# Relative-position attention: the raw band product computed on 128 instead of 256 columns a head

## What was changed

The table has 128 columns (embK[1..128] minus embK[0]) where it had 256, of which the right 128 were all embK[128] minus embK[0]. The product of a head has 128 columns, so the four heads of half a step share one bank and one `band_raw` stage; there are two such stages a step instead of four. ScalarE then writes the same 256 columns a head to `praw` in two instructions of 512 elements a partition: a copy of the 128 columns, and a copy of the last column, broadcast over 128. The column for embK[0], zero in the difference, is no longer in the table, so the skewed reads begin one element earlier. The stage stands at other slots of the timetable, and the bank is taken to be held for 0.8 instead of 0.6 slots.

```diff
-            for pair in range(2):
-                at(r0 - 16.5 + 3.5 * blk + 0.7 * pair, "band_raw", s, 2 * blk + pair)
+            at(r0 - 16.2 + 3.5 * blk, "band_raw", s, blk)
             at(r0 - 15 + 3.5 * blk, "band_write", s, blk)
             at(r0 - 9 + 4 * blk, "band_read", s, blk)
...
-HOLD = {..., "band_raw": 0.6, ...}
+HOLD = {..., "band_raw": 0.8, ...}
...
-        bandtab = sb("bandtab", [SPLIT, WIN], BF16)
+        bandtab = sb("bandtab", [SPLIT, P], BF16)
...
                 elif stage == "band_write":
-                    sp.wait_ge(praw_ready, n("praw_ready", "band_raw", s, 2 * blk + 1))
+                    sp.wait_ge(praw_ready, n("praw_ready", "band_raw", s, blk))
...
                     src = bs[v % 4]                                  # band_read
                     if tile_of(s):
-                        e.dma_start(band[i], bass.AP(src, P, [[BROW - 1, P], [P * BROW, HB], [1, WIN]])).then_inc(band_in[i], 16)
+                        e.dma_start(band[i], bass.AP(src, P - 1, [[BROW - 1, P], [P * BROW, HB], [1, WIN]])).then_inc(band_in[i], 16)
...
                 elif stage == "band_raw":                            # TensorE
-                    s, pair = k
+                    s, blk = k
                     i = s % QRING
                     pe.wait_ge(qs_in[i], q_loads(s))
                     pe.wait_ge(bandtab_ready, 1)
                     pe.wait_ge(*free)
-                    for j in range(2):
-                        mm = e.matmul(m[:, j * WIN:(j + 1) * WIN], qs[i][0:SPLIT, 2 * pair + j, :], bandtab[:],
+                    for j in range(HB):
+                        mm = e.matmul(m[:, j * P:(j + 1) * P], qs[i][0:SPLIT, HB * blk + j, :], bandtab[:],
                                       start=True, stop=True)
                     mm.then_inc(raw_summed, 1)
...
                 if stage == "tables":                                # VectorE, once
-                    then_step(e.tensor_scalar(bt_f[:, 0:P], embk6[:, 0:P], embk6[:, 0:1], None, ALU.subtract))
-                    then_step(e.tensor_scalar(bt_f[:, P:WIN], embk6[:, VOCAB - 1:VOCAB].broadcast_to([SPLIT, P]), embk6[:, 0:1], None,
-                                              ALU.subtract))
+                    then_step(e.tensor_scalar(bt_f, embk6[:, 1:VOCAB], embk6[:, 0:1], None, ALU.subtract))
...
                 elif stage == "band_raw":                            # ScalarE
-                    s, pair = k
-                    act.wait_ge(raw_summed, n("raw_summed", "band_raw", s, pair))
-                    v = 2 * s + pair // 2
+                    s, blk = k
+                    act.wait_ge(raw_summed, n("raw_summed", "band_raw", s, blk))
+                    v = 2 * s + blk
                     if s:
                         act.wait_ge(band_out[(v - 2) % 4], 16 * ((v - 2) // 4 + 1))
-                    e.activation(praw[:, 2 * pair:2 * pair + 2, :].rearrange("p h c -> p (h c)"), m[:], ACT.Copy).then_inc(praw_ready, 1)
+                    dst, src = praw[:, HB * blk:HB * blk + HB, :], m[:].rearrange("p (h c) -> p h c", h=HB)
+                    e.activation(dst[:, :, 0:P], src, ACT.Copy)
+                    e.activation(dst[:, :, P:WIN], src[:, :, P - 1:P].broadcast_to([P, HB, P]), ACT.Copy).then_inc(praw_ready, 1)
```

More of the change, by code:

```diff
@@ L216 @@
             "tail_wo": "lin_ready", "tail_ff": "lin_ready", "ternary": "threshold_ready"}
-HOLD = {"turn_x": 0.8, "project_q": 2.0, "project_k": 2.0, "far": 1.8, "project_v": 1.8, "band_raw": 0.6, "max_rows": 0.9,
+HOLD = {"turn_x": 0.8, "project_q": 2.0, "project_k": 2.0, "far": 1.8, "project_v": 1.8, "band_raw": 0.8, "max_rows": 0.9,
         "relative": 1.0, "relative_sum": 1.4, "out_norm": 1.5, "tail_attT": 0.6, "tail_x1T": 0.6, "tail_wo": 1.3,
@@ L541, in sync_program @@
                     if tile_of(s):
-                        e.dma_start(band[i], bass.AP(src, P, [[BROW - 1, P], [P * BROW, HB], [1, WIN]])).then_inc(band_in[i], 16)
+                        e.dma_start(band[i], bass.AP(src, P - 1, [[BROW - 1, P], [P * BROW, HB], [1, WIN]])).then_inc(band_in[i], 16)
                     else:
                         low, high = slice(0, HALF), slice(HALF, P)
-                        e.dma_start(band[i][low, :, 0:P], bass.AP(src, P, [[BROW - 1, HALF], [P * BROW, HB], [1, P]])).then_inc(band_in[i], 16)
+                        e.dma_start(band[i][low, :, 0:P], bass.AP(src, P - 1, [[BROW - 1, HALF], [P * BROW, HB], [1, P]])).then_inc(band_in[i], 16)
                         e.dma_start(band[i][low, :, P:WIN], bass.AP(src, 0, [[BROW, HALF], [P * BROW, HB], [1, P]])).then_inc(band_in[i], 16)
                         e.dma_start(band[i][high, :, 0:P], bass.AP(src, HALF * BROW, [[BROW, HALF], [P * BROW, HB], [1, P]])).then_inc(band_in[i], 16)
-                        e.dma_start(band[i][high, :, P:WIN], bass.AP(src, HALF * (BROW - 1) + 2 * P,
+                        e.dma_start(band[i][high, :, P:WIN], bass.AP(src, HALF * (BROW - 1) + 2 * P - 1,
                                                                      [[BROW - 1, HALF], [P * BROW, HB], [1, P]])).then_inc(band_in[i], 16)
@@ L859, in vector_program @@
                     dve.wait_ge(table_in, 16 * N_TABLE)
-                    bt_f, bt_p = x1[1][0:SPLIT, :], x1[0][0:SPLIT, :]
-                    bt_h = relout[0:SPLIT, 0:2].rearrange("p i t h c -> p (i t h c)").bitcast(BF16)
-                    then_step(e.tensor_scalar(bt_f[:, 0:P], embk6[:, 0:P], embk6[:, 0:1], None, ALU.subtract))
-                    then_step(e.tensor_scalar(bt_f[:, P:WIN], embk6[:, VOCAB - 1:VOCAB].broadcast_to([SPLIT, P]), embk6[:, 0:1], None,
-                                              ALU.subtract))
+                    bt_f, bt_p = x1[1][0:SPLIT, 0:P], x1[0][0:SPLIT, 0:P]
+                    bt_h = relout[0:SPLIT, 0].rearrange("p t h c -> p (t h c)").bitcast(BF16)
+                    then_step(e.tensor_scalar(bt_f, embk6[:, 1:VOCAB], embk6[:, 0:1], None, ALU.subtract))
                     for part in range(3):
```

## The program it belongs to

```python
def _rel_idx(seq_len):
    r = jnp.arange(seq_len)
    dist = r[None, :] - r[:, None]
    return jnp.clip(dist, -MRP, MRP) + MRP          # MRP = 64, so 129 values
idx = _rel_idx(seq_len)
rk = embK[idx]
rv = embV[idx]
...
logits = jnp.einsum('bhqd,bhkd->bhqk', q, k) + jnp.einsum('bhqd,qkd->bhqk', q, rk)
w = jax.nn.softmax(logits, axis=-1)
out = jnp.einsum('bhqk,bhkd->bhqd', w, v) + jnp.einsum('bhqk,qkd->bhqd', w, rv)
...
x = x + _layernorm(attn(_layernorm(x)))             # attn: the above, then @ Wo.T + bo
x = x + _layernorm(ternary_linear(_layernorm(x)))
```

## Where the time went without the edit

| | before |
|---|---|
| median of 3 runs | 2980.91 us |
| the profiled execution: its own time / its span | 2982.92 us / 2980.7 us |
| granted TensorE clock, mean | 0.978 |
| TensorE matmul busy | 2767.9 us (93%) |
| TensorE weight load busy | 2070.9 us (69%) |
| VectorE busy | 1912.6 us (64%) |
| ScalarE busy | 1547.0 us (52%) |
| GpSimd busy | 974.2 us (33%) |
| chain of waits that ended last | PE 73%, DVE 14%, issue 6%, ACT 5%, POOL 2%, DMA 1% |

### Its profile

The page is one execution under the profiler, slowest core; times in us unless marked ns, Lnnn a source line. Parts: engine busy times, 40 slices in busy tenths (PEclk is TensorE's granted clock), DMA queues, the critical chain, the costliest instruction groups (busy, mean ns, idle before and its releaser), DMA issues.

```text
span 2980.7 us, 109914 instructions
## 1 busy us (share of the span) xinstructions
PE 2767.9 (93%) x47074; PEld 2070.9 (69%) x47074; DVE 1912.6 (64%) x4964; ACT 1547.0 (52%) x2913; POOL 974.2 (33%) x2283
## 2 busy tenths in 40 slices
PE   5799999999999999999999999999999999999994
PEld 3477777677776777767776777767777677777772
DVE  6766567666675666755676556765567666676653
ACT  1355565455555555555555555545556455555650
POOL 4104323333334323343233332333323433331025
PEclk9799999999999999999999999999999999999996
DMA  7445644456454464445535555446554446454400
GB/s 204 150 139 165 161 140 134 116 150 171 124 147 131 139 161 128 132 140 154 160 113 137 160 144 155 116 118 169 159 148 118 124 144 176 123 144 141 121 22 19
DMA packets 602882, 409.49 MB, mean 137 GB/s; under 512 B 145690, under 2 KB 602266, under 8 KB 602266
## 3 DMA queue, kind: packets, MB, share of 16 engines
q1 hardware_dynamic: 602394, 402.46, 48.1%
HBM read 206.77 MB, written 194.90 MB: 135 GB/s over the span
## 4 chain that ended last, share of the span: by engine, by line
PE 73%; DVE 14%; issue 6%; ACT 5%; POOL 2%; DMA 1%; SPq 0%; DVEq 0%; POOLq 0%; ACTq 0%
PE oacc L716 15%; PE scores L655 14%; PE logitsT L678 13%; PE logitsT L683 6%; PE misc L734 5%; DVE maxes L954 5%; PE misc L785 4%; PE misc L615 4%; DVE junk L951 4%; PE misc L747 3%; PE misc L639 3%; ACT wxr L1101 2%; PE misc L629 2%; PE misc L759 1%; POOL rs L1134 1%
## 5 line engine op out<-in xcount | busy, mean ns | idle before, releaser
L951 DVE CUSTOM_DVE_ANT_1 junk<-scores,bands 128x512 bf16<-128x512 f32 x988 | 680.9, 689 | 839.1 <-PE scores L655 824.8
L678 PE MATMUL logitsT<-qs,ks 98*128 98x128 bf16 (+3 forms) x9088 | 990.9, 215 | 31.8 <-ACT wxr L1101 23.5
L1101 ACT ACTIVATE wxr<-logitsT 128x512 f32<-128x512 f32 x1024 | 595.2, 600 | 677.2 <-PE logitsT L678 674.5
L678 PEld LDWEIGHTS logitsT<-qs,ks 98*128 98x128 bf16 (+1 forms) x9088 | 678.7, 99 | 271.0 <-issue 101.8
L1101 ACT ACTIVATE wy<-logitsT 128x512 f32<-128x512 f32 x1024 | 587.0, 597 | 435.5 <-PE logitsT L678 425.5
L655 PE MATMUL scores<-ks,qs 101*128 101x256 bf16 (+10 forms) x4096 | 708.5, 291 | 62.4 <-DVE maxes L954 34.2
L954 DVE TENSOR_REDUCE maxes<-scores 128x1 f32<-128x512 f32 x1024 | 701.4, 685 | 5.9 <-PE scores L655 5.9
L655 PEld LDWEIGHTS scores<-ks,qs 96*128 96x128 bf16 (+3 forms) x4096 | 303.0, 99 | 239.7 <-DVE maxes L954 98.1
L683 PE MATMUL logitsT<-ident,bands 128*128 128x128 f32 x2048 | 468.1, 280 | 0.0
L1129 POOL TENSOR_SCALAR rs<-rs 128x1 int32<-128x1 int32 (+1 forms) x224 | 42.8, 191 | 1100.2 <-DVE rs L848 1098.0
L1081 ACT ACTIVATE praw<-misc 128x512 f32<-128x512 f32 x512 | 306.0, 599 | 56.9 <-PE misc L639 48.7
(11 more groups left out here) (115 smaller groups left out, 2499.3 us busy)
## 6 DMA issues: line engine op xcount, KB each, us to landing
bs<-praw SPq DMA_DIRECT2D x256, 512.0 KB, 3.9
bands<-bs SPq DMA_DIRECT2D x224, 512.0 KB, 4.4
ks<-kd SPq DMA_DIRECT2D x64, 384.0 KB, 5.1
qs<-qd SPq DMA_DIRECT2D x112, 192.0 KB
bands<-bs SPq DMA_DIRECT2D x128, 128.0 KB, 3.5
qd<-qparts SPq DMA_DIRECT2D x64, 192.0 KB, 3.0
kd<-kparts SPq DMA_DIRECT2D x64, 192.0 KB, 2.5
qd<-qparts SPq DMA_DIRECT2D x64, 128.0 KB, 2.6
```

What stands on the lines that cost most here:

```text
L678: mm = e.matmul(lt[:, c * P + q0:c * P + q1], kk[0:depth, h, kt * P:(kt + 1) * P], qs[i][0:depth, h, q0:q1], start=q0 == 0, stop=not near, ...
L951: e.tensor_tensor_reduce(junk[:], scores[:, 0:512].rearrange("p (a c) -> p a c", a=2), banded, 1.0, LOWEST, ALU.add, ALU.max, mx[:, h, 0:1 ...
L1101: e.activation(dst, src, ACT.Exp).then_inc(exp_ready, 1)
```

## Measured

Run time went down by 1.8%.

The changed kernel takes 2928.57 us (median of four runs, 2922.62 to 2930.35), beside 2980.86 us of the kernel before on the same chip: a ratio of 0.982, 95% interval 0.9803 to 0.9837, or 52.3 us less.

A forecast was written before the change was run, and what follows sets the result against it. The prediction took TensorE to bound the kernel in the steady stretch: 2980.9 us before, minus 56 us of band columns, plus 14 us taken back, gives 2939 us, range 2921 to 2970 us.

The forecast's parts named there:

- TensorE is the limit, so columns come off the end nearly one for one: Steady stretch: TensorE busy 576.9 of 600 us, little of it waiting, so removed columns should shorten the kernel nearly fully.
- 0.11 us for a matmul of 256 columns and 0.055 us for one of 128, so 56 us: Band matmuls on TensorE: 1024 before and after, each 0.055 us shorter, taking 56 us from TensorE.
- A quarter, 14 us, is taken back by late exponentials, other banks and less cover for VectorE: Back-to-back ScalarE copies, other misc banks and less matmul work hiding VectorE's row maxima were expected to return 14 us.
- Late exponentials may cost 77 us: TensorE waits in order for exponentials 0.6 us late; half of 154 us shows, giving 3002 us; slower had chance 0.07.

## Afterwards

### Why the prediction came out right, and where it was wrong

**The time and the direction were right, the reason only in part.** Forecast were 2939 us, in a range of 2921 to 2970; measured were 2928.6 us, 52.3 us less than before where 42 had been forecast.

**The main cause.** The gain has two parts of like size, and neither is the 56 us of columns arriving whole. "Waiting" is here what the distances between TensorE's matmul starts exceed their usual values by. Beside the kernel before, the columns shorten the usual distances by 54 to 59 us. But with the columns alone, in the old timetable, the kernel took 2962.4 us, 18.9 us less: its waiting grew by 32.9 us. With all of the change but the columns (one band stage for four heads, sharing one bank, at one place, and still 1024 columns for the four heads) it took 2953.4 us, 27.9 us less: its waiting shrank by 25.4 us. Together the two take the columns out and leave the waiting about as it was, and the whole is 52.3 us.

That the forecast lies near the measured time is in part luck: some 37 of the 56 us of columns don't arrive by themselves, and a gain of 28 us that was not forecast stands against that.

**How the placement does it.** At score matmuls of the third and seventh head of a step TensorE is ahead of VectorE and waits for it to free a bank of scores. In 28 of the 128 steps of the kernel before, one of the two band stages of a half step stood ahead of that wait and the other behind it. The one ahead was free, the one behind was paid for. The changed kernel puts the work of both ahead, with half the columns, so about the same 0.22 us fills the wait as before, and the stage behind is gone. At one such place the stretch up to the weighted sums took 2.71 us before, 2.59 with the columns alone and 2.26 in the changed kernel; it took 2.26 with the old column count at the new place too. At the new place the columns are worth nothing there, and the place is worth 0.45 us. Over the 28 places that is 11.9 to 12.6 us in the kernels with the new place and 128 or 256 columns. Moving the stages alone, with four stages and their own banks kept, gave 18.4 us of the 27.9. The other 10 or so come with the shared bank: with the stages only moved, the time from the preceding start into the matmuls that turn the attention's output (`out_norm`) was 80.6 us instead of 68.8, and the profile shows them waiting 15.0 us for ScalarE to copy a band bank out, which they don't in the changed kernel. That the sharing does it, and not the new bank plan or ScalarE's pair of copies that come with it, is argued and not shown.

**Step by step.**

- "TensorE is the limit, so columns come off the end nearly one for one": wrong as it stands. The 96% busy of the steady stretch hides waits of up to 0.2 us under the matmul rows. Alone the columns brought 18.9 of 56 us, on top of the moved stages 23.8 us, and on top of all the rest of the change 24.8 us. The whole change came near one for one, 52.3 us, only because its other parts gave 27.9 us.
- "0.11 us for a matmul of 256 columns and 0.055 us for one of 128, so 56 us": right as the work taken from TensorE. Inside a band stage they follow each other at 112 and 55 ns, and the usual distances fell by 58.8 us. The weight load doesn't set the distance at 128 columns; at 64 columns it fell to 28 ns. The Trainium skill, "TensorE: Matmul & The Clock Gate", section "Back-to-back issue gap", gives some 81 ns for a stream of pairs of weight load and matmul at 128 columns, and about 56 ns for an isolated matmul's gap. The trace shows 55 ns with a new weight for each matmul, so the second figure is the one that held; with 81 ns the columns would have given 1024 x (0.112 - 0.081) = 32 us, an estimate from that page's figure.
- "A quarter, 14 us, is taken back by late exponentials, other banks and less cover for VectorE": wrong in its parts. The less cover (less matmul work under which VectorE's row maxima hide) is real and larger than that: with the columns alone only 18.9 of 56 us arrived. The back-to-back copies and the other banks and places, taken for a cost, were a gain of 27.9 us with the column count kept. Over the whole change 3.7 us are missing from the 56 where 14 had been forecast. The prediction saw the new timetable only as a cost.
- "Late exponentials may cost 77 us": the mechanism is small here. A third ScalarE instruction of 0.6 us ahead of the pair, 256 times, made the changed kernel 11.1 us slower, and TensorE's waits for exponentials grew by 10.7 us.

### What to carry to other kernels

Work that is taken from a busy in-order engine is worth what stands behind its next wait, not what it measures; ahead of a wait, and shorter than it, it is free, and it may pay more to move a piece from behind a wait to ahead of it than to halve it. Look at starts, not at busy time: compare the distance between two fixed instructions on both sides of the wait. And a change that shrinks a stage also changes its place and its bank, so the two should be run apart before the gain is given to the smaller work.

### What the runs showed of the hardware

- A wait of 0.2 us of TensorE hides under the rows of its matmuls: with the old columns at the new place, four score matmuls form one row group of 0.84 us with no idle time shown, where three of 0.40 us and one of 0.39 us with 0.20 us of idle time stand in the other kernels, and the whole stretch is 1.66 us in both. The wait is still there: the last score matmul starts 0.28 us after the third of the four, where the third starts 0.06 us after the second.
- ScalarE reads one PSUM column broadcast over 128 (four of them in an instruction) at nearly the price of a plain copy of 512 elements: 613 and 601 ns.
- The matmul distance still went by columns at 64 of them with a new weight of 128 columns each time: 28 ns, beside 55 ns at 128 columns and 112 ns at 256.
